# Second shared FFN in split F32R, routing three groups ahead, halved set scores, double slot buffers, expert loads spread over the turns

### Which function is being tuned?

```python
scores = jax.nn.sigmoid(x @ gate_w)                       # x: layer norm of the residual stream
scores_b = scores + bias[None, :]
gs = scores_b.reshape(-1, 8, 8)                           # 8 sets of 8 experts
group_scores = jnp.sum(jax.lax.top_k(gs, 2)[0], axis=-1)
gidx = jax.lax.top_k(group_scores, 4)[1]                  # 4 sets are kept
tmp = jnp.where(score_mask, scores_b, -jnp.inf)
topk_ids = jax.lax.top_k(tmp, 6)[1]
topk_w = 2.5 * take(scores, topk_ids) / sum
# slot of a token in its expert: its rank among the expert's tokens, dropped from CAP on
y = sum of topk_w * expert(x), gathered and added back by slot
shared = jax.nn.silu(x @ ws_gate) * (x @ ws_up) @ ws_down
out = residual + y + shared
```

### What does the change do?

- The shared FFN's and the router's matmuls run on F32R operands: each operand is split into a high part and a rest, and each product is three matmuls in place of one F32 matmul. Gate and up columns share three blocks of 128. Router logits are made with experts on partitions and transposed back.
- Routing runs ahead: in turn g TensorE makes the shared FFN of group g, the counts of g + 1 and the transposes and logits of g + 2; the layer norm of g + 3 is made in it. ScalarE writes the normalised rows, VectorE the rests.
- A set's best two are found by elementwise maxima and minima of halves in place of 32 MAX8; chosen sets and experts are marked by match_replace in place of an index search, a one-hot and a reduction.
- Slot and token numbers have two buffers, with a semaphore each.
- The store of the first normalised group is issued ahead of the experts' weights, of which one expert is loaded per turn.
- The residual add reads PSUM directly, tile by tile. The turns are written out in place of a loop on TensorE, ScalarE and VectorE.

```diff
+        wu_h, wu_l = (sb(f"e_wu_{n}", [P, CC, 3 * P], F32R) for n in "hl")
+        wr_h, wr_l = (sb(f"e_wr_{n}", [P, CC, P], F32R) for n in "hl")
+        wd_h, wd_l = (sb(f"e_wd_{n}", [P, 2, C], F32R) for n in "hl")
+        xt = sb("e_xt", [P, E_X_GROUPS * GROUP, C])
...
+        xnT_h, xnT_l = (sb(f"e_xnT_{n}", [P, 2, CC, GROUP * P], F32R) for n in "hl")
+        hT_h, hT_l = (sb(f"e_hT_{n}", [P, 2, GROUP * P], F32R) for n in "hl")
...
-        slot_now = sb("e_slot_now", [P, GROUP, 8], U32)
-        token_now = sb("e_token_now", [P, GROUP], U32)
-        up = ps("e_up", [P, 2, 2, GROUP * P])
+        slot_now = sb("e_slot_now", [P, 2, GROUP, 8], U32)
+        token_now = sb("e_token_now", [P, 2, GROUP], U32)
...
+            load_x(0)
+            sp.dma_start(w_route[:, :, 0:E2], gate_w.rearrange("(c p) e -> p c e", p=P)).then_inc(route_loaded, 16)
+            sp.dma_start(bias_all[:], bias.unsqueeze(0).broadcast_to([P, E2])).then_inc(route_loaded, 16)
+            load_x(1)
+            for dst, src in ((wg_ring, ws_gate), (wu_ring, ws_up)):
+                sp.dma_start(dst[:, RING - 1, :, :], src.rearrange("(c p) o -> p c o", p=P)).then_inc(w_loaded, 16)
+            for f, (rows, at) in enumerate(HALF):
+                sp.dma_start(sil[rows, at, :], ws_down[P * f:min(P * (f + 1), H2), :]).then_inc(w_loaded, 16)
+            sp.wait_ge(set_up, SET_UP)
...
+            zeros = weight_rows[0:CAP, :, :].rearrange("p i e -> p (i e)")
+            for k in range(2):
+                half = slice(C // 2 * k, C // 2 * (k + 1))
+                sp.dma_start(xs[TOKENS:ROWS2, half], zeros).then_inc(rows_set, 16)
+                sp.dma_start(out[TOKENS:ROWS2, half], zeros).then_inc(rows_set, 16)
+            sp.dma_start(xs[TOKENS:ROWS2, C:XC], zeros[:, 0:E2]).then_inc(rows_set, 16)
+            store_rows(0)
+            for g in range(2, E_X_GROUPS):
+                load_x(g)
+            store_rows(1)
+            store_weights(0)
+            store_rows(2)
             for g in range(GROUPS):
                 if g + 1 < GROUPS:
+                    store_weights(g + 1)
+                if g == RING - 1:
+                    sp.wait_ge(w_split, 5)
+                load_expert(g)
+                for i in (GROUP - 2, GROUP - 1):
+                    sp.wait_ge(pj_taken[i % 2], out_use(g, i) // 2 + 1)
                 sp.dma_start(group_rows(out[0:TOKENS, :], g), group_tiles(g)).then_inc(x_stored, 16)
-                if g + X_GROUPS < GROUPS:
+                if g + 3 < GROUPS:
+                    store_rows(g + 3)
+                if g + E_X_GROUPS < GROUPS:
                     sp.wait_ge(x_stored, 16 * (g + 1))
-                    load_x(g + X_GROUPS)
+                    load_x(g + E_X_GROUPS)
...
+            scatter(0, 0)
+            scatter(1, 1)
+            with pool.Fori(1, GROUPS // 2) as n:
+                scatter(2 * n, 0)
+                scatter(2 * n + 1, 1)
...
+            def thrice(out, lh, ll, rh, rl, start, stop):
+                pe.matmul(out, lh, rh, start=start, stop=False)
+                pe.matmul(out, lh, rl, start=False, stop=False)
+                return pe.matmul(out, ll, rh, start=False, stop=stop)
...
+            def project(g, m):
...
+                for c in range(CC):
+                    cols = slice(P * m, P * (m + 1))
+                    ins = thrice(up[:, m, :], wu_h[:, c, cols], wu_l[:, c, cols], xnT_h[:, g % 2, c, :],
+                                 xnT_l[:, g % 2, c, :], c == 0, c == CC - 1)
+                ins.then_inc(up_full, 1)
+            def output(g, i):
+                if i == 0:
+                    pe.wait_ge(h_split, g * 2 + 2)
+                bank_free(out_use(g, i))
+                for f, (rows, at) in enumerate(HALF):
+                    cols = slice(P * i, P * (i + 1))
+                    ins = thrice(pj[:, i % 2, :], hT_h[rows, at, cols], hT_l[rows, at, cols], wd_h[rows, at, :],
+                                 wd_l[rows, at, :], f == 0, f == 1)
+                ins.then_inc(pj_full, 1)
+            for c in range(CC):
+                transposes(0, c)
+            pe.wait_ge(w_split, 1)
+            route(0)
+            route_back(0)
+            for c in range(CC):
+                transposes(1, c)
+            counts(0)
+            route(1)
+            route_back(1)
+            pe.wait_ge(w_split, 5)
+            for g in range(GROUPS):
+                for m in range(3):
+                    project(g, m)
+                if g + 2 < GROUPS:
+                    transposes(g + 2, 0)
+                    transposes(g + 2, 1)
+                if g + 1 < GROUPS:
+                    counts(g + 1)
+                if g + 2 < GROUPS:
+                    transposes(g + 2, 2)
+                    transposes(g + 2, 3)
+                    route(g + 2)
+                output(g, 0)
+                output(g, 1)
+                if g + 2 < GROUPS:
+                    route_back(g + 2)
+                output(g, 2)
+                output(g, 3)
...
+            def normalise(g):
+                act.wait_ge(rstd_ready, g + 1)
+                if g > 0:
+                    act.wait_ge(xn_stored, g * 16)
+                    act.wait_ge(pj_full, turn_use(g - 1, CC - 1) + 1)
+                for i in range(GROUP):
+                    ins = nc.scalar.activation(xn[:, i, :], x_tile(g, i), ACT.Identity, bias=offset[:, i:i + 1],
+                                               scale=rstd[:, i:i + 1])
+                ins.then_inc(xn_ready, 1)
+            def take_x(g, c):
+                act.wait_ge(pj_full, turn_use(g, c) + 1)
+                nc.scalar.copy(xnT_h[:, g % 2, c, :], pj[:, c % 2, :]).then_inc(x_high, 1)
...
             root(0)
+            normalise(0)
+            act.wait_ge(route_loaded, 32)
+            nc.scalar.copy(wr_h[:], w_route[:]).then_inc(w_high, 1)
             for c in range(CC):
+                take_x(0, c)
+            take_logits(0)
+            root(1)
+            normalise(1)
+            scores(0)
+            for c in range(CC):
+                take_x(1, c)
+            act.wait_ge(w_loaded, 64)
...
+            take_logits(1)
+            scores(1)
+            root(2)
+            normalise(2)
+            act.wait_ge(w_split, 5)
+            for g in range(GROUPS):
+                for f in range(2):
+                    silu(g, f)
+                    hidden_high(g, f)
+                if g + 2 < GROUPS:
+                    for c in range(CC):
+                        take_x(g + 2, c)
+                    take_logits(g + 2)
+                    scores(g + 2)
+                if g + 3 < GROUPS:
+                    root(g + 3)
+                    normalise(g + 3)
...
+                by_set = biased[:, :, 0:E2].rearrange("p i (s e) -> p i s e", s=SETS)
+                for out, source, op in ((four, by_set, ALU.max), (four_low, by_set, ALU.min)):
+                    steps.mark(dve.tensor_tensor(out[:], source[:, :, :, 0:4], source[:, :, :, 4:8], op))
+                steps.wait()
+                for out, source, op in ((two, four, ALU.max), (two_low, four, ALU.min), (two_rest, four_low, ALU.max)):
+                    steps.mark(dve.tensor_tensor(out[:], source[:, :, :, 0:2], source[:, :, :, 2:4], op))
+                steps.wait()
...
+                steps.mark(dve.tensor_tensor(one_next[:], one_next[:], one_low[:], ALU.max))
+                steps.wait()
+                steps.mark(dve.tensor_tensor(set_score[:, :, 0:SETS], one[:], one_next[:], ALU.add))
...
-                    ins = dve.max_index(set_index[:, i, :], set_order[:, i, :], set_score[:, i, :])
+                    ins = dve.match_replace(set_left[:, i, :], set_order[:, i, :], set_score[:, i, :], -FAR)
                 steps.mark(ins)
                 steps.wait()
...
-                steps.mark(dve.tensor_reduce(set_kept[:], set_onehot[:].rearrange("p i k s -> p i s k"), AX.X, ALU.add))
-                steps.wait()
...
+                steps.mark(dve.tensor_scalar(set_far[:], set_left[:, :, 0:SETS], -FAR, -OUT_OF_CHOICE, ALU.not_equal,
+                                             ALU.mult))
...
-                    ins = dve.max_index(best_i[:, i, :], best[:, i, :], biased[:, i, :])
+                    ins = dve.match_replace(left[:, i, :], best[:, i, :], biased[:, i, :], -FAR)
...
-                steps.mark(dve.tensor_tensor(onehot[:], expert_iota[:].unsqueeze(1).unsqueeze(1).broadcast_to(shape),
-                                             best_f[:].unsqueeze(3).broadcast_to(shape), ALU.is_equal))
-                steps.wait()
-                dve.tensor_reduce(chosen[:], onehot[:].rearrange("p i k e -> p i e k"), AX.X, ALU.add)\
-                    .then_inc(chosen_ready, 1)
+                dve.tensor_scalar(chosen[:], left[:, :, 0:E2], -FAR, None, ALU.is_equal).then_inc(chosen_ready, 1)
...
+                if g > 1:
+                    dve.wait_ge(scattered[g % 2], g // 2 * SCATTERS)
```

(154 more changed lines are left out.)

225 lines of the change are left out of this document (105 added, 120 removed).

### What does the profiler show before the change?

How to read it: one execution, slowest core, us unless ns; L and a number is a source line. 1 busy time by engine, 2 the same in 40 slices (tenths; PEclk the granted TensorE clock), 3 DMA queues, 4 the chain that set the end, 5 groups by cost and what they waited for, 6 DMA issues and landing times. The chain is left out here.

```text
span 2948.3 us, 35893 instructions
## 1 busy us (share of the span) xinstructions
PE 2580.9 (88%) x11121; PEld 1441.3 (49%) x11122; DVE 1354.1 (46%) x2726; ACT 719.3 (24%) x1405; POOL 864.4 (29%) x1205
## 2 busy tenths in 40 slices
PE   6999999985999996999996999999559985688986
PEld 4666666653454543444443444444224443466664
DVE  5666666662223221222222588796736663122221
ACT  4555545441111110111111222222012221011110
POOL 1121121210121111455553020110007766344443
PEclk9999999997999998999998999999768886789998
DMA  2000000006222113555554010100263221599994
GB/s 100 1 29 28 28 28 28 14 15 236 57 56 73 43 43 113 106 89 90 93 88 105 15 36 29 43 29 18 66 181 90 89 75 31 137 249 259 261 249 106
DMA packets 137432, 252.61 MB, mean 86 GB/s; under 512 B 34320, under 2 KB 43536, under 8 KB 137360
## 3 DMA queue, kind: packets, MB, share of 16 engines
q1 hardware_dynamic: 79376, 120.94, 13.0%
q0 software_dynamic: 35584, 64.69, 11.9%
q10 hardware_dynamic: 22400, 66.07, 7.4%
HBM read 167.66 MB, written 83.98 MB: 85 GB/s over the span
## 5 line engine op out<-in xcount | busy, mean ns | idle before, releaser
L1487 PE MATMUL d_qkv_p<-w_p,d_xnT 128*128 128x512 f32 x736 | 331.1, 594 | 0.0
L1211 PE MATMUL c_up<-w,c_xgT 128*128 x576 | 273.5, 598 | 1.6 <-ACT c_xgT L1238 1.6
L414 ACT ACTIVATE a_w<-a_sc,a_shift 128x256 f32<-128x256 f32 (+3 forms) x512 | 228.6, 533 | 146.5 <-PE a_sc L327 141.5
L830 PE MATMUL b_up<-b_xnT,w_p 128*128 128x512 f32 x512 | 240.9, 634 | 16.1 <-DVE b_hT L1017 16.1
L1882 POOL DMA_INDIRECT table<-e_token_now,e_slot_now x192 | 207.0, 1078 | 62.5 <-issue 62.5
L1487 PEld LDWEIGHTS d_qkv_p<-w_p,d_xnT 128*128 128x128 f32 x736 | 135.7, 191 | 148.1 <-issue 148.1
L257 POOL TENSOR_TENSOR a_carrier<-a_shift 128x1 f32<-128x1 f32 x128 | 42.0, 328 | 520.7 <-ACT a_w L414 520.7
L830 PEld LDWEIGHTS b_up<-b_xnT,w_p 128*128 128x128 f32 x512 | 104.0, 205 | 146.8 <-issue 129.8
L1506 PE MATMUL d_op<-d_wo,d_aoT 128*128 128x512 f32 x256 | 124.7, 633 | 39.3 <-ACT d_aoT L1571 39.3
L1211 PEld LDWEIGHTS c_up<-w,c_xgT 128*128 128x128 f32 x576 | 104.8, 192 | 107.3 <-issue 107.2
L1196 PE MATMUL c_yp<-w,c_hT 128*128 x288 | 137.5, 600 | 6.4 <-DMA w<-in_w_down_dram 5.3
(11 more groups left out here) (278 smaller groups left out, 4897.7 us busy)
## 6 DMA issues: line engine op xcount, KB each, us to landing
wg_ring<-in_w_gate_dram ACTq DMA_DIRECT2D x56, 384.0 KB, 4.0
wu_ring<-in_w_up_dram ACTq DMA_DIRECT2D x56, 384.0 KB, 5.3
wd_ring<-in_w_down_dram ACTq DMA_DIRECT2D x56, 384.0 KB, 6.8
x<-a_xt SPq DMA_DIRECT2D x8, 1024.0 KB, 4.3
b_xt<-x SPq DMA_DIRECT2D x8, 1024.0 KB, 5.6
rows<-b_xn SPq DMA_DIRECT2D x8, 1024.0 KB, 4.2
x<-b_xt SPq DMA_DIRECT2D x8, 1024.0 KB, 6.0
d_xt<-x SPq DMA_DIRECT2D x32, 256.0 KB, 2.8
```

Of the source, the lines that this page charges most:

```text
L414: nc.scalar.activation(w[:, s % W_RING, r, P * kc:SEQ], sc[:, r, P * kc:SEQ], ACT.Relu, bias=shift[:], scale=ATTN_SCALE).then_inc(sc_taken, 1)
L830: ins = pe.matmul(up[:, 2 * (f % 2) + k, :], w[:, c, P * f:P * (f + 1)], xnT[:, c, :], start=(c == 0), stop=(c == CC - 1))
L1211: ins = pe.matmul(up[:, p, :], xgT[:, p, P * c:P * (c + 1)], w13[:, bass.ds(e * CC + c, 1), :].rearrange("p a f -> p (a f)"), start=(c == ...
L1487: ins = pe.matmul(qkv_p[:, j, :], xnT[:, l % 2, P * c:P * (c + 1)], w_p[:, c, C * j:C * (j + 1)], start=(c == 0), stop=(c == CC - 1))
```

### What were the times without the change?

| | us |
|---|---|
| median of 3 runs (lowest, highest) | 2946.07 (2943.84, 2948.85) |
| profiled execution, its own time | 2950.14 |
| profiled execution, span | 2948.3 |
| GpSimd's first slot turn (of 8) begins at | 2216.86 |
| GpSimd's last slot turn begins at | 2480.32 |

### What was predicted before the run?

GpSimd's indirect DMAs were taken to pace the stage: 8 turns of 34.3 us from 2171 end near 2445, 69 us earlier than 2514. With 2 us given back, 2946 - 69 + 2 = 2879 us, range 2855 to 2906.

### What happened to the run time?

Faster: a run takes 2.6% less time than it did.

The changed kernel takes 2869.46 us (2865.65 to 2871.52, four runs) against 2944.95 us (2942.98 to 2948.85), a ratio of 0.9738 with a 95% interval of 0.9723 to 0.9753: 77 us or 2.6% faster by the ratio, 75.5 us by the medians. The forecast was 2879 us.

The account below looks back on a forecast made before the run.

Parts of the forecast that it names:

- The opening: Before GpSimd's first slots: moving the first store ahead saves 35 us, the counts about 10 more; first slots near 2171.
- 10 for the counts: Before the first slots: about 10 us saved because the counts no longer stand behind the shared FFN.
- The gaps: Between GpSimd's slot turns: 22.7 us in seven nearly vanish with two slot buffers, if VectorE's turn stays under 34 us.
- the turn: GpSimd's 24 indirect DMAs a group, 1.08 us each and about 0.33 us of issue: 33.8 us; eight turns of 34.3 us.
- The matmuls: TensorE's F32R passes in place of F32: turn below 25 us, the benefit bounded by GpSimd's own 24 DMAs a group.

### Why was the prediction right?

The forecast said that GpSimd's 192 indirect DMAs pace the stage, that the first of them would start some 45 us earlier and that the gaps between groups would nearly close: 2879 us, range 2855 to 2906. Measured were 2869.46 us against 2944.95. The main cause of the gain is that these DMAs start earlier and then run with few gaps: in the traces they end 82.4 us earlier, of which 43.3 us are the earlier start, 17.5 us the gaps, and 16.4 us the DMAs themselves, which VectorE no longer holds up; 2.7 us are one pause that is gone, and 2.7 us the steps from a turn's first instruction to its first DMA.

The opening. The forecast took off 35 us for the store of the first normalised rows, which stood behind eight experts' weights, and 10 for the counts, and had the first slots at 2171 us; they came at 2173.6. The parts were other than it said. With that store alone moved ahead the old kernel took 2914.8 us, 33 us less by the ratio (30 by the medians). Its trace has GpSimd idle 33.8 us less ahead of the first slots, but only 24 us of that is waiting, since the shared FFN's gate and up products end near 2167 us either way. The rest came mostly from TensorE: idle for 20 us before, it then ran its down projection in 16.1 us, at 1.2 GHz (granted clock 0.50); without the idle time it took 8.5 us, at 2.4 GHz (1.00). In the changed kernel the same store is worth less, which fits that no down projection stands ahead of the counts there: with the weights of seven experts put back ahead of it, the first slots came 25 us later and the kernel took 2887.7 us, 18 us more. The other 18 of the 43 us came with the rest of the change. Some 7 of them are the wait for the shared FFN's weights ahead of the first statistics (14.96 us idle before, 7.96 after), which the forecast did not name; the remaining 11 stand where it had 10 for the counts, but no run moved the routing alone. So the sum of 45 us was nearly met, in part by luck.

The gaps. The forecast had them vanish thanks to two slot buffers if VectorE stayed under 34 us a turn. They fell from 22.7 to 5.2 us. VectorE was busy 21.3 us of a 32.3 us turn, and otherwise waited most for TensorE's down projection. Two buffers alone, in the old kernel, closed all seven and took it to 2920.5 us, 25 us less. The single buffer had made VectorE wait for the landing (4.8 to 7.8 us), which delayed the next rows; TensorE idled 4 to 7 us a turn and came back with a mean clock of 0.65 to 0.74, and the counts came late. So three of the seven turns took 39 to 40 us where the others took 35 to 38, and the gap after each was 5.3 to 5.5 us in place of 1.6. With two buffers TensorE was at full clock (1.00) and every turn after the first took 33.4 to 33.9 us. So the long turns too came from the single buffer, unless the loop on VectorE, which that run also wrote out, had a part in them. In the changed kernel a single buffer costs 11 us.

The step that was mis-sized is the turn. The forecast took 1.08 us and 0.33 us of issue as an indirect DMA's own cost, so 33.8 us for 24 and 274 us for eight turns of 34.3. They took 256 us, 32.0 a turn, and the gaps are in that. The mean of 1.08 us held two DMAs in most turns that stood behind a VectorE instruction with two SBUF operands, 2.5 us behind the 2.29 us residual add and 2.34 us behind the one-hot, in place of 0.97. Cutting these instructions into four in the old kernel, with the same work, took the eight runs of 24 DMAs from 265.7 to 253.1 us and the kernel to 2935.5 us, 9 us less by the medians (4 to 18 by the ratio's interval). The forecast had seen the one-hot go, but counted it as VectorE's time alone, and kept the DMA's mean as its price.

The matmuls. The forecast gave F32R no gain of its own, as GpSimd bounds it. That held roughly. F32 matmuls put back into the changed kernel, with the rests left out of the product, cost 10.5 us, and idle time of GpSimd at the hand-overs rose from 5.2 to 14.5 us. So the faster matmuls are worth far less than the 77 us, but not nothing. TensorE's turn was put below 25 us; it was busy 26.1 us of 32.3 over five turns, at a mean granted clock of 0.84, and 29.7 of 34.2 with F32, at 0.91. The old kernel's TensorE, busy 33.6 us of 34 at full clock, has more work in a turn than a pace of 31 us allows; that kernel was not run at that pace.

The three parts done alone in the old kernel, store order, two buffers and short VectorE instructions, gave 32.7, 24.7 and 10.9 us by the ratios, 68.3 in all, of 77 for the whole; the three were not run together. Not tried were the routing ahead, the halved set scores and the spread expert loads each by itself. The experts' stage, read from its first load to the end of the span, is 3.6 us shorter in the trace after, with no cause shown.

### What carries over to other kernels?

Find the engine whose queue of small steps sets the stage and ask what each of its idle times and each of its long steps waits for; here one buffer and the place of one 1 MB store in a queue were worth 25 and 33 us in the old kernel, with not one instruction of arithmetic changed. A buffer that is shared by a producer and a transfer can cost more than the short gap at each hand-over (1.6 us here), when the producer's delay leaves TensorE idle and at a lower clock afterwards: the gaps after the slow turns were 5.3 to 5.5 us. Read the minimum of a repeated step beside its mean: where they differ, look at what the other engines did in the long ones before you take the mean as the step's price.

### What did the runs show of the hardware?

- GpSimd's indirect DMA takes 0.97 us and 0.30 us of issue to the next. Under a VectorE tensor_tensor of two SBUF operands it ends 0.84 to 0.87 us after that instruction does, 2.5 us at worst; under a tensor_reduce of 2.8 us it takes 0.97. What of an indirect DMA it is that waits was not measured.
- The same 16 matmul records took 16.10 us where TensorE had idled 19.6 us, worked 3.6 and idled 3.8, and 8.47 us where it had hardly idled, at a granted clock of 0.50 (1.2 GHz) and 1.00 (2.4 GHz).
- At full clock four F32 matmuls of 512 columns take 3.5 us in the gate and up products, 0.88 us each; three F32R ones, which take the place of one, take 0.69 us.
- A pause between two of GpSimd's DMAs, with nothing in the trace that ends it, stands at the same place, the 18th DMA of the fifth turn, in all four profiled executions with one slot buffer and one semaphore (2.94 to 2.96 us in three forms of the old kernel, 5.39 us in the changed one), and in none of the four with two. Its cause was not followed up.
